# A causal mask moved from a VectorE addition to a TensorE product with the identity

## The chip, the core and the metric

The kernel runs on one core of a Trainium2 chip. The metric is device time in microseconds (us) for one execution; a median over several executions is given, and one further execution is profiled. Five engines work side by side: TensorE (PE in the profile, its weight loads PEld), VectorE (DVE), ScalarE (ACT), GpSimd (POOL) and SyncE (SP), each with an instruction stream of its own, and they wait for each other through semaphores. Scores and other products are made in eight banks of PSUM, B[0] to B[7], of 128 partitions x 512 fp32 values each.

## What is computed

The input x has 8 sequences of 256 tokens with 256 features. Three blocks follow each other: half of a mixture-of-experts FFN is added to x, then a latent attention, then the same FFN again. The attention, cut to what matters:

```
scores = einsum('bhqd,bhkd->bhqk', q_full, k_full) * scale      # 16 heads, 256 x 256
scores = where(key > query, -inf, scores)
attn   = softmax(scores, axis=-1)
out    = einsum('bhqk,bhkd->bhqd', attn, v)
x      = x + out.reshape(...) @ w_o.T
```

## The kernel before, in words

The attention stage handles one sequence b after the other, and for each of them four groups gi of four heads (HG = 4). One pair (b, gi) is called a pass here, with c = 4 b + gi; there are 32 passes. Sequences 1 to 6 run in a hardware loop of two sequences a turn, the first and the last stand outside it (pairs, line 428). A sequence has two tiles of 128 queries and two of 128 keys.

In a pass the scores are made in three units, one bank each. Unit 0 (B[0]) has the first 128 queries against the first 128 keys for four heads, 4 x 128 columns, as fp32 products of qt0 and kt0 (line 788). Units 1 and 2 (B[1], B[2]) have the second 128 queries against all 256 keys for two heads each, 2 x 256 columns; each head is three fp32r products of high and low parts (split3, lines 420 to 422). The first 128 columns of a head in units 1 and 2 need no mask; the last 128 do, and in unit 0 every head's 128 do. The mask is one 128 x 128 tile, 0 on and below the diagonal and -1e30 above it, the same for all heads.

The order on each engine is written out by hand in `sequence` and keeps to a software pipeline in which the next pass's queries are made while this pass's softmax runs:

- PE: a piece of the next sequence's latents (gi = 1: transpose_x; 2: down_projections, fp32r products of wqa; 3: transpose_latents), scores of units 0, 1, 2, queries of pass c + 1 for both tiles (ten fp32r products of 512 columns, lines 420 to 422, 765 and 766), head outputs of pass c - 1 (lines 811 and 814), transposes of the next queries' tile 0 (line 772), transposes of probabilities of unit 0 (line 803), transposes of the next queries' tile 1, output projection of pass c - 1 (wvo with oth and otl), transposes of probabilities of units 1 and 2.
- DVE: maxima of units 0, 1, 2 (each: addition of the mask, line 1578, then a negated maximum over the keys into nmax, line 1579), reciprocals of the sums (1584), rotation of the next queries (1564 to 1566), in pass 2 rotation of the keys, low part otl of the head outputs (helper, 1168), low part of the next queries.
- ACT: exponentials of unit 0 (one ACTIVATE a head with its sum read out after it, line 1070), copies of the two query tiles out of their banks into qsb (line 1055), exponentials of units 1 and 2, high part oth of the head outputs (line 1087), further copies.
- POOL: the probabilities times the reciprocals (line 1797) and the sum of the rotated queries in qsb (line 1791), in the order unit 0, both query tiles, units 1 and 2.

A `Link` is DVE's helper for two dependent instructions of its own: it raises the semaphore v_link and waits for it; `per` is the number of links in a sequence. In the first sequence DVE also adds the first FFN's gathered rows to x (`combine`, three tiles a pass), each behind a DMA of its own.

Of the kernel before, what the change touches and what calls it, by code (L numbers as in the profile page):

```python
# [8 lines left out]
F32R = mybir.dt.float32r  # L9
I32 = mybir.dt.int32  # L10
U32 = mybir.dt.uint32
ALU = mybir.AluOpType
# [3 lines left out]
P = 128  # L16
HID = 256
KH = HID // P
NSEQ, SEQ = 8, 256
# [6 lines left out]
NHG = NH // HG  # L26
# [59 lines left out]
def build(nc, d, out):  # L86
    with ExitStack() as ctx:
        def sb(name, shape, dt=F32, c=ctx):
            return c.enter_context(nc.sbuf_tensor(name, shape, dt))

        def sem(name):
            return ctx.enter_context(nc.semaphore(name))
# [10 lines left out]
        wqa_l = sb("wqa_l", [P, KH, QA], F32R)  # L103
        ident = sb("ident", [P, P])
        mask = sb("mask", [P, P])
        before = sb("before", [P, P], F32R)
        ones = sb("ones", [P, P], F32R)
        small = sb("small", [P, NSMALL])
# [60 lines left out]
        th = [sb(f"th{i}", [P, 3, 2, P], F32R, c=apart) for i in range(2)]  # L169
        tl = [sb(f"tl{i}", [P, 3, 2, P], F32R, c=apart) for i in range(2)]  # L170
        rt2 = sb("rt2", [P, 2, HG, DR], c=apart)
        kt0 = [sb(f"kt0{i}", [P, P], c=apart) for i in range(2)]
        qt0 = sb("qt0", [P, HG, P], c=apart)
# [89 lines left out]
        B = [ctx.enter_context(nc.psum_tensor(f"B{i}", [P, 512], F32)) for i in range(8)]  # L263
# [7 lines left out]
        sp_id = sem("sp_id")  # L271
# [146 lines left out]
        def split3(mm, out_, lh, ll, rh, rl, start, stop, **kw):  # L418

            mm(out_, lh, rh, start=start, stop=False, **kw)  # L420
            mm(out_, lh, rl, start=False, stop=False, **kw)  # L421
            return mm(out_, ll, rh, start=False, stop=stop, **kw)  # L422
# [125 lines left out]
        def _(pe):  # L548
            mm, tr = nc.tensor.matmul, nc.tensor.transpose
# [186 lines left out]
            def attention():  # L736
# [38 lines left out]
                def queries_read(c, j):  # L775
                    if j == 0:
                        pe.wait_ge(a_qt, 2 * c + 1)
                    else:
                        pe.wait_ge(v_qt, c + 1)

                def scores(c, u, par):
                    j, heads, nk = (0, range(4), 1) if u == 0 else (1, range(2 * u - 2, 2 * u), 2)
                    queries_read(c, j)
                    if not (isinstance(c, int) and c == 0):
                        pe.wait_ge(a_e, 3 * c - 2 + u)
                    for i, h in enumerate(heads):
                        if u == 0:
                            last = mm(B[0][:, i * P:(i + 1) * P], qt0[:, h, :], kt0[par][:, :], start=True, stop=True)  # L788
                            continue
                        last = split3(mm, B[u][:, i * nk * P:(i + 1) * nk * P], qth[:, h, :], qtl[:, h, :],  # L790
                                      th[par][:, 2, :, :], tl[par][:, 2, :, :], True, True)
                    last.then_inc(t_s, 1)

                def transpose_probs(c, u):
# [55 lines left out]
                def sequence(b, par, first, last):  # L850
                    for gi in range(NHG):
# [5 lines left out]
                        for u in range(NUNIT):  # L857
                            scores(c, u, par)
# [33 lines left out]
                c = NHG * NSEQ - 1  # L892
# [269 lines left out]
        def _(dve):  # L1162
            V = nc.vector
            link = Link(dve, v_link)
# [20 lines left out]
            def low_xt(f, t):  # L1185
                T = f * NT + t
                dve.wait_ge(a_xh, T + 1)
                if T >= 2:
                    dve.wait_ge(t_u, T - 1)
                minus(xl[t % 2][:, :, :], B[6 + t % 2][:, 0:HID].rearrange("p (k n) -> p k n", k=KH),  # L1190
                      xh[t % 2][:, :, :]).then_inc(v_xl, 1)
# [13 lines left out]
            def ffn(f):  # L1205
# [3 lines left out]
                def variances_of(i):  # L1209
                    ts = slice(2 * i, 2 * i + 2)  # L1210
                    if f == 0 and i in (1, 3):
                        dve.wait_ge(sp_x1 if i == 1 else sp_x2, 16)
                    for j in range(2):
                        V.bn_stats(st6[:, j, :], x[:, 2 * i + j, :]).then_inc(v_link, 1)
                    link.n += 2
                    dve.wait_ge(v_link, link.base + link.n)
                    dve.sem_inc(v_turn, 1)
                    for j in range(2):
                        V.bn_aggr(mv[:, 2 * i + j, :], st6[:, j, :]).then_inc(v_link, 1)
                    link.n += 2  # L1220
                    dve.wait_ge(v_link, link.base + link.n)
                    V.tensor_scalar(ve[:, ts], mv[:, ts, 1], LN_EPS, None, ALU.add)
                    V.tensor_scalar(nm[:, ts], mv[:, ts, 0], -1.0, None, ALU.mult).then_inc(v_st, 1)
# [6 lines left out]
                def low_weights(name):  # L1230
                    high_done(dve, name)
                    if name == "sd":
                        w = SHARED_CHUNKS[2][1]
                        minus(wsd_l[:, 0:2, :], wsd_raw[:, 0:2, :], wsd_h[:, 0:2, :])
                        minus(wsd_l[0:w, 2, :], wsd_raw[0:w, 2, :], wsd_h[0:w, 2, :]).then_inc(v_wl, 1)
                    else:
                        raw, hi, lo = weight(name)
                        minus(lo, raw, hi).then_inc(v_wl, 1)
# [6 lines left out]
                def sigmoid(b):  # L1245
                    a, z, n = span(b)
                    dve.wait_ge(a_en, R0 + b + 1)
                    link(V.tensor_scalar(sg[:, a:z, :], en[:, a:z, :], 1.0, None, ALU.add))
                    link(V.reciprocal(sg[:, a:z, :], sg[:, a:z, :]))
# [8 lines left out]
                def ties(b):  # L1258

                    a, z, n = span(b)  # L1260
                    ge = cge[:, 0:n, :, :]
                    link(V.tensor_tensor(ge, ge, tri8.unsqueeze(1).broadcast_to([P, n, NE, NE]), ALU.mult))
                    dve.wait_ge(v_gt, R0 + b + 1)
                    link(V.tensor_tensor(ge, ge, cgt[:, 0:n, :, :], ALU.max))
# [84 lines left out]
                if f == 0:  # L1349
                    variances_of(0)  # L1350
                    variances_of(1)
                    low_xt(f, 0)
                    low_weights("gate")
                    low_weights("up")
                    variances_of(2)
                    variances_of(3)
                    dve.wait_ge(sp_c, 2 * 16)
                    V.tensor_scalar(before[:, :], mask[:, :], -1.0, None, ALU.is_lt)
                    V.tensor_scalar(ones[:, :], mask[:, :], 1.0, None, ALU.is_lt)
                for t in range(NT):  # L1360
                    if t + 1 < NT:
                        low_xt(f, t + 1)
                    if f == 0 and t < 4:
                        variances_of(4 + t)
                    if f == 1 and t == 0:
                        variances_of(7)
                    for b, (a, z) in enumerate(BATCHES):
                        if t == z:
                            sigmoid(b)
                        if t == z + 1:  # L1370
                            ties(b)
                        if t == z + 2:
                            chosen(b)
                        if t == z + 3:
                            positions(b)
                    middle(t)
                    for b, (a, z) in enumerate(BATCHES):
                        if t == z:
                            compare(b)
                        if t == z + 1:  # L1380
                            counted(b)
                        if t == z + 2:
                            weights_of_picks(b)
                        if t == z + 3:
                            slots(b)
                    if f == 0 and t in (4, 9, 10, 15):
                        low_weights({4: "sd", 9: "qa", 10: "e00", 15: "wa"}[t])

                last_b = len(BATCHES) - 1
                for i in (4, 7):  # L1390
                    last = V.memset(B[i][96:P, 2 * P:3 * P], 0.0)
                last.then_inc(v_zero, 1)
                n = DOWNS_FIRST[f]
# [104 lines left out]
            def attention():  # L1498
# [74 lines left out]
                def maxima(c, u):  # L1573
                    dve.wait_ge(t_s, 3 * c + u + 1)
                    nh = 4 if u == 0 else 2
                    s_ = B[u][:, :].rearrange("p (h n) -> p h n", h=nh)
                    diag = s_ if u == 0 else s_[:, :, P:SEQ]
                    link(V.tensor_tensor(diag, diag, mask[:, :].unsqueeze(1).broadcast_to([P, nh, P]), ALU.add))  # L1578
                    V.tensor_reduce(nmax[:, u, 0:nh], s_, AX.X, ALU.max, negate=True).then_inc(v_m, 1)  # L1579

                def reciprocals(c, u):
# [53 lines left out]
                rotate_queries(0)  # L1635
                low_queries(0)
                start = linked[0] + link.n
                per = 5 + 3 * NHG

                def sequence(b, par, first, last):  # L1640
                    link.at(b * per + start)
# [249 lines left out]
```

## Time and profile before

| | |
|---|---|
| three runs | 846.27, 847.05, 848.31 us; median 847.05 |
| profiled execution | 847.42 us |
| its span, first to last instruction | 845.6 us |
| mean granted TensorE clock | 0.938 |
| busy: PE, PEld, DVE, ACT, POOL | 693.2, 605.2, 565.2, 461.0, 354.0 us |
| the attention stage | about 225 to 655 us of the span |

How to read it: the busy times are of the whole span and overlap. A matmul's end in the trace is modelled, so two matmuls in a row are compared by their starts. Line numbers (L1578) are those of the code above. The name on the right of an arrow is what was read; "x4" is a count of instructions put together; in brackets stands the engine's idle time before an instruction and what ended it.

### The profile page before, as it was taken

How to read it: one execution, taken by the hardware profiler on the slowest of the kernel's cores; microseconds unless marked ns; L12 is line 12 of the kernel's file. 1: busy time of each engine (PE TensorE's matmuls, PEld its weight loads, DVE VectorE, ACT ScalarE, POOL GpSimd, SP SyncE). 2: the span in 40 equal slices, each digit the busy share in tenths (PEclk: the TensorE clock that was granted, in tenths of full speed). 3: DMA queues.
4: the chain of work that ended last, by engine and by line, in shares of the span. 5: the costliest groups of instructions: out<-in, count | busy, mean ns of one | idle time of the engine just before them, and what ended most of it. 6: DMA issues, size and time to landing. Idle time of an engine off the chain costs nothing.

```text
span 845.6 us, 17065 instructions
## 1 busy us (share of the span) xinstructions
PE 693.2 (82%) x4582; PEld 605.2 (72%) x4582; DVE 565.2 (67%) x1737; ACT 461.0 (55%) x1466; POOL 354.0 (42%) x456
## 2 busy tenths in 40 slices
PE   4786879997678669798889979888898988499991
PEld 4686769987466548677767867776776877399981
DVE  5876757785555756777776677677673658277765
ACT  4772236664244446676676767567665561166650
POOL 1664625553122233443452444345242066155545
PEclk9896989999799689999999999999999999599996
DMA  9315449533201100000000000000000524244428
GB/s 336 133 67 241 158 116 270 154 121 131 76 19 56 38 26 1 1 2 2 0 0 0 0 0 0 0 0 0 0 1 1 200 84 141 89 124 130 130 87 289
DMA packets 39094, 68.13 MB, mean 81 GB/s; under 512 B 9792, under 2 KB 27680, under 8 KB 37216
## 3 DMA queue, kind: packets, MB, share of 16 engines
q1 hardware_dynamic: 32208, 48.15, 18.1%
q0 software_dynamic: 6816, 19.15, 6.0%
q8 instruction: 32, 0.52, 0.3%
q14 instruction: 38, 0.31, 0.1%
HBM read 41.85 MB, written 28.63 MB: 83 GB/s over the span
## 4 chain that ended last, share of the span: by engine, by line
PE 30%; issue 30%; POOL 16%; DVE 9%; DMA 6%; ACT 6%; SPq 1%; POOLq 0%; DVEq 0%; ACTq 0%
PE B L420 8%; PE B L422 6%; PE B L421 6%; POOL prob L1797 6%; POOL xs_d L1722 5%; POOL qsb L1791 3%; PE B L652 2%; DMA yg_first<-yt_d 2%; ACT prob L1070 1%; PE B L772 1%; DMA small<-in_small 1%; DMA yt_d<-yb,dest 1%; PE B L695 1%; PE B L694 1%; PE B L677 1%
## 5 line engine op out<-in xcount | busy, mean ns | idle before, releaser
L1797 POOL TENSOR_TENSOR prob<-prob,rcp 128x512 f32<-128x512 f32 x96 | 98.8, 1043 | 191.1 <-DVE rcp L1584 191.1
L1070 ACT ACTIVATE prob<-B,nmax 128x128 f32<-128x128 f32 (+1 forms) x256 | 104.8, 429 | 75.3 <-DVE nmax L1579 75.3
L1754 POOL DMA_INDIRECT yt_d<-yb,dest x78 | 77.2, 990 | 88.4 <-ACT yb L1002 77.9
L1722 POOL DMA_INDIRECT xs_d<-xn,slot x64 | 64.5, 1008 | 66.1 <-DVE slot L1299 36.6
L772 PE MATMUL B<-ident,qsb 128*128 128x128 f32 x256 | 41.2, 285 | 37.9 <-POOL qsb L1791 37.9
L1579 DVE TENSOR_REDUCE nmax<-B 128x2 f32<-128x512 f32 (+1 forms) x96 | 66.4, 692 | 3.3
L772 PEld LDWEIGHTS B<-ident,qsb 128*128 128x128 f32 x256 | 29.8, 146 | 51.6 <-issue 51.5
L1578 DVE TENSOR_TENSOR B<-B,mask 128x256 f32<-128x256 f32 (+1 forms) x96 | 49.3, 513 | 21.0 <-PE B L788 21.0
L420 PE MATMUL B<-we_h,rxh 128*128 x156 | 59.8, 383 | 3.6 <-DVE rxl L1168 1.9
L420 PE MATMUL B<-gs_h,xh 128*128 128x352 f32 (+1 forms) x128 | 47.8, 374 | 17.4 <-DVE xl L1168 13.9
L1168 DVE TENSOR_TENSOR rxl<-B,rxh 128x256 fp32r<-128x256 f32 x78 | 33.1, 425 | 37.6 <-ACT rxh L982 37.3
L803 PE MATMUL B<-ident,prob 128*128 128x128 f32 x384 | 55.3, 282 | 2.2 <-POOL prob L1797 2.0
L1081 ACT COPY pt<-B 128x256 f32<-128x256 f32 x64 | 24.4, 382 | 59.2 <-PE B L803 59.2
L1070 ACT ACTIVATION_READ_ACCUMULATOR prob<-B,nmax 128x1 f32 x256 | 54.6, 213 | 0.0
L989 ACT ACTIVATE rsilu<-B 128x176 f32<-128x176 f32 x78 | 24.8, 318 | 50.6 <-PE B L422 50.6
L420 PE MATMUL B<-wvo_h,oth 128*128 128x256 f32 x128 | 41.0, 320 | 13.2 <-DVE otl L1168 12.9
L422 PE MATMUL B<-we_h,rxl 128*128 x156 | 51.7, 332 | 0.0
L421 PE MATMUL B<-we_l,rxh 128*128 x156 | 51.7, 331 | 0.0
L1791 POOL TENSOR_TENSOR qsb<-qsb,rt 128x256 f32<-128x256 f32 x64 | 45.3, 728 | 9.7 <-DVE rt L1566 9.7
L803 PEld LDWEIGHTS B<-ident,prob 128*128 128x128 f32 x384 | 46.0, 146 | 3.0 <-POOL prob L1797 2.5
L1002 ACT ACTIVATE yb<-B,sel 128x256 f32<-128x256 f32 x78 | 37.1, 476 | 19.5 <-PE B L695 17.7
L652 PE MATMUL B<-ident,xs 128*128 128x128 f32 x156 | 31.6, 286 | 17.6 <-DMA xs<-xs_d 17.6
(231 smaller groups left out, 2406.1 us busy)
## 6 DMA issues: line engine op xcount, KB each, us to landing
xs<-xs_d SPq DMA_DIRECT2D x78, 136.0 KB
yg_first<-yt_d SPq DMA_DIRECT2D x16, 256.0 KB, 2.5
yg<-yt_d SPq DMA_DIRECT2D x16, 256.0 KB, 4.4
we_raw<-in_we SPq DMA_DIRECT2D x4, 704.0 KB, 10.8
xs_d<-in_padrows SPq DMA_DIRECT2D x16, 136.0 KB
keep_d<-web SPq DMA_DIRECT2D x2, 1024.0 KB, 9.4
wo_raw<-in_wo SPq DMA_DIRECT2D x2, 1024.0 KB, 5.1
web<-keep_d SPq DMA_DIRECT2D x2, 1024.0 KB, 11.1
```

Of the source, the lines that this page charges most:

```text
L420: mm(out_, lh, rh, start=start, stop=False, **kw)
L421: mm(out_, lh, rl, start=False, stop=False, **kw)
L422: return mm(out_, ll, rh, start=False, stop=stop, **kw)
L772: last = tr(B[6 + j][:, h * P:(h + 1) * P], qsb[:, j, h, :], ident[:, :])
L803: last = tr(B[PROB_BANK[u]][:, i * P:(i + 1) * P], prob[:, u, src * P:(src + 1) * P], ident[:, :])
L1070: last = fn(prob[:, u, i * w:(i + 1) * w], B[u][:, i * w:(i + 1) * w], ACT.Exp, bias=nmax[:, u, i:i + 1], accum_out=rsum[:, u, i:i + 1])
L1578: link(V.tensor_tensor(diag, diag, mask[:, :].unsqueeze(1).broadcast_to([P, nh, P]), ALU.add))
L1579: V.tensor_reduce(nmax[:, u, 0:nh], s_, AX.X, ALU.max, negate=True).then_inc(v_m, 1)
L1722: G.indirect_dma_start(out=xs_d[:, :], out_offset=bass.IndirectOffsetOnAxis(slot[:, t, j:j + 1], 0), in_=xn[:, t, :], in_offset=None).then ...
L1754: G.indirect_dma_start(out=yt_d[:, :], out_offset=bass.IndirectOffsetOnAxis(dest[:, s % 4:s % 4 + 1], 0), in_=yb[:, s % NY, :], in_offset= ...
L1791: G.tensor_tensor(qsb[:, j, :, KVL:P], qsb[:, j, :, KVL:P], rt2[:, j, :, :], ALU.add).then_inc(g_q, 1)
L1797: G.tensor_tensor(place, place, rcp[:, u, 0:nh].unsqueeze(2).broadcast_to([P, nh, 512 // nh]), ALU.mult).then_inc(g_n, 1)
```

## The change

A product of the identity with the mask is the first product into each bank of scores: it starts the accumulation group on the columns that the mask covers, with the mask tile repeated for each head as the moving operand. All products of the scores then add to it (start=False). The addition on DVE and its link go, so a sequence has 5 links instead of 5 + 3 x 4. Mask and identity are copied once to fp32r tiles by DVE, before the first FFN's loop over tiles. In `scores` the wait for the queries' copies (queries_read) now stands behind the new product, the wait for the exponentials that last read the bank ahead of it.

```diff
+        mask_r = sb("mask_r", [P, P], F32R)
+        ident_r = sb("ident_r", [P, P], F32R)
...
                 def scores(c, u, par):
                     j, heads, nk = (0, range(4), 1) if u == 0 else (1, range(2 * u - 2, 2 * u), 2)
-                    queries_read(c, j)
                     if not (isinstance(c, int) and c == 0):
                         pe.wait_ge(a_e, 3 * c - 2 + u)
+
+                    nh = len(heads)
+                    diag = B[u][:, :].rearrange("p (h n) -> p h n", h=nh)[:, :, (nk - 1) * P:nk * P]
+                    mm(diag, ident_r[:, :], mask_r[:, :].unsqueeze(1).broadcast_to([P, nh, P]), start=True, stop=False,
+                       skip_group_check=True)
+                    queries_read(c, j)
                     for i, h in enumerate(heads):
                         if u == 0:
-                            last = mm(B[0][:, i * P:(i + 1) * P], qt0[:, h, :], kt0[par][:, :], start=True, stop=True)
+                            last = mm(B[0][:, i * P:(i + 1) * P], qt0[:, h, :], kt0[par][:, :], start=False, stop=True,
+                                      skip_group_check=True)
                             continue
                         last = split3(mm, B[u][:, i * nk * P:(i + 1) * nk * P], qth[:, h, :], qtl[:, h, :],
-                                      th[par][:, 2, :, :], tl[par][:, 2, :, :], True, True)
+                                      th[par][:, 2, :, :], tl[par][:, 2, :, :], False, True,
+                                      skip_group_check=True)
                     last.then_inc(t_s, 1)
...
                     V.tensor_scalar(ones[:, :], mask[:, :], 1.0, None, ALU.is_lt)
+                    V.tensor_copy(mask_r[:, :], mask[:, :])
+                    dve.wait_ge(sp_id, 16)
+                    V.tensor_copy(ident_r[:, :], ident[:, :])
...
                     s_ = B[u][:, :].rearrange("p (h n) -> p h n", h=nh)
-                    diag = s_ if u == 0 else s_[:, :, P:SEQ]
-                    link(V.tensor_tensor(diag, diag, mask[:, :].unsqueeze(1).broadcast_to([P, nh, P]), ALU.add))
                     V.tensor_reduce(nmax[:, u, 0:nh], s_, AX.X, ALU.max, negate=True).then_inc(v_m, 1)
...
-                per = 5 + 3 * NHG
+                per = 5
```

## Rows read from the trace of the kernel before

**Rows 1.** Grouped lines, shapes apart, 400 to 600 us: busy us, mean ns | idle before.

```profile
L772 PE MATMUL B<-ident,qsb 128*128 128x128 f32 x128 | 19.6, 276 | 14.9 <-POOL qsb L1791 14.9
L1578 DVE TENSOR_TENSOR B<-B,mask 128x256 f32<-128x256 f32 x34 | 14.4, 422 | 0.0
L421 PEld LDWEIGHTS B<-tl,qth 128*128 128x128 f32 x64 | 12.2, 190 | 0.0
L1578 DVE TENSOR_TENSOR B<-B,mask 128x512 f32<-128x512 f32 x17 | 11.8, 694 | 10.5 <-PE B L788 10.5
```

**Rows 2.** Timeline of PE, a pass with gi = 0: start us, duration us, instruction.

```profile
459.08 1.06 PE L788 MATMUL B<-kt,qt 128*128 128x128 f32 x8
459.89 0.37 PE L420 MATMUL B<-th,qth 128*128 128x256 f32 x1
460.09 0.28 PE L421 MATMUL B<-tl,qth 128*128 128x256 f32 x1
...
461.35 0.39 PE L420 MATMUL B<-wq_h,th 128*128 128x512 f32 x1
...
463.41 0.39 PE L766 MATMUL B<-wq,tl 128*128 128x512 f32 x1
...
467.30 0.38 PE L420 MATMUL B<-wvo_h,oth 128*128 128x256 f32 x1
```

**Rows 3.** Timelines of ACT and DVE in the same pass.

```profile
463.84 0.37 ACT L1055 COPY qsb<-B 128x256 f32<-128x256 f32 x1 [0.35 <-PE B L766]
...
466.56 0.69 DVE L1168 TENSOR_TENSOR otl<-B,oth 128x512 fp32r<-128x512 f32 x1 [0.31 <-ACT oth L1087]
```

**Rows 4.** Timeline of PE, the pass with gi = 1 behind it.

```profile
470.15 1.06 PE L788 MATMUL B<-kt,qt 128*128 128x128 f32 x8
...
474.56 0.39 PE L766 MATMUL B<-wq,tl 128*128 128x512 f32 x1
...
478.49 0.36 PE L420 MATMUL B<-wvo_h,oth 128*128 128x256 f32 x1
```

**Rows 5.** Timelines of ACT and PE, the pass with gi = 2.

```profile
487.39 0.38 ACT L1055 COPY qsb<-B 128x256 f32<-128x256 f32 x1 [0.36 <-PE B L766]
...
489.38 0.63 PE L772 MATMUL B<-ident,qsb 128*128 128x128 f32 x4 [0.59 <-POOL qsb L1791]
...
492.82 0.38 PE L420 MATMUL B<-wvo_h,oth 128*128 128x256 f32 x1 [1.94 <-DVE otl L1168]
```

**Rows 6.** Timelines of PE and ACT, two passes with gi = 3.

```profile
447.45 1.06 PE L788 MATMUL B<-kt,qt 128*128 128x128 f32 x8
...
456.69 0.36 PE L420 MATMUL B<-wvo_h,oth 128*128 128x256 f32 x1
...
495.88 1.06 PE L788 MATMUL B<-kt,qt 128*128 128x128 f32 x8
...
500.20 0.37 ACT L1070 ACTIVATE prob<-B,nmax 128x128 f32<-128x128 f32 x1 [2.12 <-DVE nmax L1579]
...
501.59 0.66 ACT L1055 COPY qsb<-B 128x256 f32<-128x256 f32 x2
...
505.51 0.36 PE L420 MATMUL B<-wvo_h,oth 128*128 128x256 f32 x1
```

**Rows 7.** Timeline of DVE, first pass of the second sequence.

```profile
314.15 0.17 DVE L1584 RECIPROCAL rcp<-rsum 128x4 f32<-128x4 f32 x1
```

**Rows 8.** Timeline of DVE before the first FFN's loop over tiles.

```profile
15.97 0.23 DVE L1358 TENSOR_SCALAR before<-mask 128x128 fp32r<-128x128 f32 x1 [1.49 <-DMA small<-in_small]
```

**Rows 9.** Windows: stretch, length, busy us of each engine, granted clock, DMA.

```profile
444.00:446.00 2.00, 2.00 (x11) 2.00 (x11) 0.95 (x3) 0.14 (x1) 0.00 (x0) 0.50 0.00 0
494.00:496.00 2.00, 2.00 (x21) 2.00 (x20) 1.00 (x4) 1.01 (x4) 0.00 (x0) 1.00 0.00 0
```

**Rows 10.** Timeline of POOL, unit 0's probabilities of two passes with gi = 3.

```profile
453.56 1.04 POOL L1797 TENSOR_TENSOR prob<-prob,rcp 128x512 f32<-128x512 f32 x1 [11.65 <-DVE rcp L1584]
502.38 1.04 POOL L1797 TENSOR_TENSOR prob<-prob,rcp 128x512 f32<-128x512 f32 x1 [10.42 <-DVE rcp L1584]
```

## The prediction

> **What bounds the kernel now.** I read the page first, for where the time lies, then the windows and the grouped lines of the attention stage, then the timelines of PE, ACT and DVE for one whole sequence, and last the list of waits. The stage makes 32 passes (8 sequences, numbered 0 to 7, of 4 passes, called pass 0 to 3 after their gi), one after the other through scores, maxima, exponentials, reciprocals, probabilities, transposes and projection. VectorE adds the mask three times in a pass: one addition of 0.694 us and two of 0.422 [rows 1], 1.54 us together. That looks like a gift, because VectorE stands between the scores and the exponentials. PE waits too: 14.9 us in 16 passes for GpSimd's sum of the queries, which comes late because the maxima came late [rows 1].
>
> The question is which wait ends last, so I follow one pass. Pass 0: the scores start at 459.08, the queries of the next pass run from 461.35 to 463.80 (463.41 + 0.39), and the output projection starts at 467.30 [rows 2]. So the queries end 4.72 us after the pass began and the projection follows 3.50 us later. What fills these 3.50 us? ACT's stream is: four exponentials of unit 0, copy of query tile 0, copy of query tile 1, then units 1 and 2, then oth. The second copy starts at 463.84 after 0.35 us of waiting for PE's last query matmul; DVE's otl at 466.56 had waited 0.31 us for ACT, and PE's projection takes otl [rows 3]. The ring is thus PE (scores, queries), ACT (copy, eight instructions of exponentials and their sums, oth), DVE (otl), PE. The additions do not lie on it: ACT had already finished unit 0 and stood waiting for PE.
>
> Pass 1 is balanced: from 470.15 the queries end (474.56 + 0.39) after 4.80 us and the projection starts at 478.49, 8.34 after the start and 3.54 after the queries [rows 4]. In pass 2 ACT's second copy again waits 0.36 us for PE, and PE waits 1.94 us for otl, which on DVE stands behind the rotation of the keys [rows 5]. Only in pass 3 are the maxima themselves late, since DVE first makes the low parts of the latents: ACT gets its maximum at 500.20, 4.32 us after the pass began, copies at 501.59, and the projection starts 9.63 us in [rows 6]. In the two sequences with a lowered clock that distance was 9.24 (447.45 to 456.69) [rows 6].
>
> **The change part by part.** *Removed:* 96 additions on DVE with the links that waited for them, 0.694 + 2 x 0.422 = 1.54 us a pass. *Added:* three fp32r products a pass on PE, 512, 256 and 256 columns, each with a weight load; two copies of 128x128 on DVE before the first FFN stage. *Moved:* the wait for the queries stands behind the product; nothing else is queued behind it, and the wait for the exponentials that free the bank, now first, is for the pass before, long done. No DMA and no other queue changes.
>
> Price of the products. In a run of 256-column fp32r products the starts are 0.115 us apart (460.09 to 461.35, eleven steps), of 512 columns 0.229 (461.35 to 463.41, nine steps); the first fp32r product after fp32 ones takes 0.20 to the next start, 0.085 more [rows 2]. Unit 0's product stands behind fp32 transposes and costs 0.229 + 0.085 = 0.31; units 1 and 2 cost 0.115 each, as unit 1 had its 0.085 before. Sum 0.54 us; in pass 2, where fp32r projections stand ahead, 0.46. That the second change back to fp32 costs nothing is my choice. Bounds: 0.46 everywhere if the switch hides, 0.63 if a second 0.085 is paid.
>
> PE has no gap ahead of the scores in passes 0 to 3, so all of it is paid before the queries end.
> - Pass 0, and the last sequence, which repeats it: ACT's second copy waits 0.54 longer, and all behind it. Sequences 2 to 6 and three passes of sequence 7: 8 x 0.54 = +4.3.
> - Pass 1: 4.80 + 0.54 + 3.50 = 8.84 against 8.34, six times: 6 x 0.50 = +3.0.
> - Pass 2: six times 0.46 = +2.8. The otl stall stays; DVE's early maxima end in more waiting for ACT.
> - Pass 3: the maximum comes 0.70 earlier (3.62 after the start), the exponentials take 501.59 - 500.20 = 1.39 and the first copy about 0.3, so ACT is ready at about 5.3; the queries, whose own short wait for those low parts is covered by the products, end at 4.72 + 0.54 = 5.26. Both meet; with 3.50 the projection starts at 8.78. Against 9.63 that is -0.85, four times, and against 9.24 -0.45, twice: -4.3.
> - The last pass has no queries behind it: 0.70 less on DVE, 0.31 more on PE: -0.4.
> - The first sequence is ruled by DVE's chain of residual additions and their loads. Passes 1 and 3 wait there for PE's queries, pass 0 for PE's weight products: nothing. Pass 2 saves the first addition, -0.7. Pass 0 of sequence 1 saves between that and all three, as the reciprocal, at 314.15 [rows 7], stands behind all maxima: 0.70 to 1.54, I take -1.1.
> - The two copies: a like instruction on the mask takes 0.23 us [rows 8], and xl, for which PE waits, is next in line: between nothing, if the stage hides them, and 0.46; I take +0.3.
>
> Sum: 4.3 + 3.0 + 2.8 - 4.3 - 0.4 - 0.7 - 1.1 + 0.3 = +3.9 us. The profiled execution took 847.42, so 851.3; the median of the three runs is 0.37 lower, which makes it 850.9. I say 851.0.
>
> A weight load of this shape takes 0.190 us [rows 1], more than the 0.115 between two starts, so loads run beside products. The Trainium skill (TensorE: Matmul & The Clock Gate, Part 3, "What overlaps and what doesn't") says that a load overlaps running matmuls only when it goes to another row group, and all 128 rows are used here. The rows contradict that. By the load figure of the same page of the Trainium skill (section LDWEIGHTS, columns / 1.2, which gives an estimate of 107 ns) three exposed loads in 26 passes would add 8.3 us and the sum would be 859.6.
>
> **The rivals.**
> - *Faster: the stall before the transposes was the bound.* PE's 14.9 us in 16 passes are 0.93 a pass. If the earlier maxima remove them and nothing behind replaces them, each of 26 passes gains 0.93 - 0.54 = 0.39: -10.1; with the single terms (-0.4 - 0.7 - 1.1 + 0.3) -12.0, so 835.4. It decides as soon as ACT's second copy does not wait for PE's last query matmul. For it: the size of the stall. Against it: that copy waits already, by 0.35 and 0.36 us [rows 3, 5]. Chance 0.12.
> - *The clock falls oftener.* In pass 2 PE idles 0.59 us for the sum and then 1.94 for otl [rows 5]. In two of six sequences the granted clock then went to 0.50, the 1.2 GHz level, where another sequence kept 1.00 [rows 9], and GpSimd's idle time up to the next pass was 11.65 instead of 10.42, 1.23 us more [rows 10]. With the sum earlier the two idle times become one of 2.5 us. If all six sequences fall: 4 x 1.23 = +4.9, 856.2. Against it: the 1.94 were mostly survived. Chance 0.16.
> - *No change.* If the switch costs nothing (20 x 0.085 = -1.7) and the two falls of the clock are gone (-2.5), 3.9 becomes -0.3: 847.1. Chance 0.18.
> - *Weight loads are exposed:* 26 x 3 x 0.190 = 14.8 more, 866.1. Against it the starts 0.115 apart [rows 2]. Chance 0.04.
>
> **How the numbers follow.** The forecast has 0.50. Up to about 0.2% (1.7 us) can't be told from no change: the three runs spread over 0.24%. The forecast, the clock and the exposed loads are slower: 0.70; no change 0.18; faster 0.12. The range takes in the no-change case, both bounds of the products' cost (-1.7 with 0.46 everywhere, 26 x 0.085 = +2.2 with 0.63) and the clock's falls: 846.5 to 857. Left out are the faster rival and the exposed loads, 0.16.
>
> **What would show it.** Right: DVE's busy time falls by about 49 us, PE's rises by some 15; ACT's wait before the second query copy grows from 0.35 to about 0.9 in passes 0 and 2 and appears in passes 1 and 3; the wait for the sum before the transposes vanishes; the wait for otl grows; scores to projection is 8.76, 8.84 and 8.78 in passes 0, 1 and 3. Wrong: the projection starts within 8.2 us of the scores in pass 0; or starts of the products further apart than 0.31 and 0.115; or more falls of the clock in pass 2 than two.

## The result and the profile after

The changed kernel takes 855.57 us (median of five executions, 852.13 to 856.05) against 847.05 (846.27 to 848.88) on the same chip: a ratio of 1.0072, 95% interval 1.0052 to 1.0091. That is 0.7% slower, 4.6 us more than the forecast of 851.0 and inside the range. The profiled execution took 855.57, its span is 853.4 us, so the spans differ by 7.8.

The page's busy times:

```profile
PE 711.8 (83%) x4678; PEld 620.5 (73%) x4678; DVE 529.2 (62%) x1643; ACT 462.7 (54%) x1466; POOL 358.5 (42%) x456
```

VectorE has 36.0 us less to do, PE 18.6 us more, and the kernel is slower: VectorE's time was cheap and PE's was not. The grouped lines of 400 to 600 us say where PE waits (columns as in [rows 1]); first a line of before that stands beside [rows 1], then three of after:

```profile
L420 PE MATMUL B<-wvo_h,oth 128*128 128x256 f32 x64 | 19.8, 310 | 8.0 <-DVE otl L1168 7.8
```
```profile
L422 PE MATMUL B<-wvo_h,oth 128*128 128x256 f32 x64 | 20.3, 317 | 14.7 <-DVE otl L1177 14.7
L774 PE MATMUL B<-ident,qsb 128*128 128x128 f32 x128 | 20.2, 280 | 1.3 <-POOL qsb L1801 1.3
L790 PEld LDWEIGHTS B<-mask_r,ident_r 128*128 128x128 f32 x48 | 9.3, 193 | 0.0
```

The 14.9 us for GpSimd's sum [rows 1] are down to 1.3, but much of the wait only moved a few microseconds on: before the output projection PE waits 14.7 us for otl instead of 7.8. The two waits together went from 22.7 to 16.0 us in 16 passes, 0.42 a pass, a little less than the products add. Pass by pass, in a sequence without a fall of the clock, PE idled 0.52, 0.84, 0.59 + 1.94 and 1.90 us before and 0.59, 0.58, 0.17 + 2.13 and 0.61 after: the wait moved whole in pass 0, nearly whole in pass 2, and shrank in passes 1 and 3. Pass 0 of before had it here:

```profile
465.75 0.63 PE L772 MATMUL B<-ident,qsb 128*128 128x128 f32 x4 [0.52 <-POOL qsb L1791]
```

The same pass as in [rows 2], PE's timeline after:

```profile
461.21 1.03 PE L812 MATMUL B<-ident,prob 128*128 128x128 f32 x8
462.00 0.48 PE L790 MATMUL B<-mask_r,ident_r 128*128 128x512 f32 x1
462.32 1.05 PE L795 MATMUL B<-kt,qt 128*128 128x128 f32 x8
463.13 0.36 PE L790 MATMUL B<-mask_r,ident_r 128*128 128x256 f32 x1
463.33 0.28 PE L422 MATMUL B<-th,qth 128*128 128x256 f32 x1
...
464.03 0.28 PE L790 MATMUL B<-mask_r,ident_r 128*128 128x256 f32 x1
464.15 0.28 PE L422 MATMUL B<-th,qth 128*128 128x256 f32 x1
...
466.91 0.39 PE L768 MATMUL B<-wq,tl 128*128 128x512 f32 x1
...
470.80 0.39 PE L422 MATMUL B<-wvo_h,oth 128*128 128x256 f32 x1 [0.58 <-DVE otl L1177]
...
473.57 0.47 PE L790 MATMUL B<-mask_r,ident_r 128*128 128x512 f32 x1
```

The products start 0.32, 0.20 and 0.12 us ahead of what follows them. From the first product to the projection it is 8.80 us (8.22 in [rows 2]), and to the next pass's first product 11.57, where the scores of [rows 2] and [rows 4] are 11.07 apart. ACT and DVE in that pass, to be laid beside [rows 3]; the last two rows of ACT are of pass 3 of the same sequence:

```profile
466.19 0.37 ACT L1064 COPY qsb<-B 128x256 f32<-128x256 f32 x1 [0.47 <-PE B L768]
467.34 0.37 ACT L1064 COPY qsb<-B 128x256 f32<-128x256 f32 x1 [0.77 <-PE B L768]
...
504.90 0.37 ACT L1079 ACTIVATE prob<-B,nmax 128x128 f32<-128x128 f32 x1 [1.38 <-DVE nmax L1589]
...
506.96 0.37 ACT L1064 COPY qsb<-B 128x256 f32<-128x256 f32 x1 [0.29 <-PE B L768]
```
```profile
470.05 0.69 DVE L1177 TENSOR_TENSOR otl<-B,oth 128x512 fp32r<-128x512 f32 x1 [0.31 <-ACT oth L1096]
```

The early maximum lets ACT end unit 0 earlier and wait longer for PE's queries: 0.47 us before the first copy and 0.77 before the second, instead of 0.35 before the second alone. In pass 3 its wait for the maximum is 1.38 us instead of 2.12 [rows 6]. Passes 2 and 3 on PE, and the granted clock between them (columns of the windows as in [rows 9]):

```profile
486.52 0.39 PE L790 MATMUL B<-mask_r,ident_r 128*128 128x512 f32 x1
...
497.04 0.39 PE L422 MATMUL B<-wvo_h,oth 128*128 128x256 f32 x1 [2.26 <-DVE otl L1177]
...
501.62 0.48 PE L790 MATMUL B<-mask_r,ident_r 128*128 128x512 f32 x1
...
510.42 0.38 PE L422 MATMUL B<-wvo_h,oth 128*128 128x256 f32 x1 [0.35 <-DVE otl L1177]
```
```profile
496.00:498.00 2.00, 0.96 (x8) 0.96 (x9) 1.97 (x9) 0.00 (x0) 0.04 (x1) 0.99 0.00 0
498.00:500.00 2.00, 2.00 (x12) 2.00 (x11) 1.21 (x5) 0.00 (x0) 0.00 (x0) 0.50 0.00 0
```

PE's two idle times of pass 2, 0.59 and 1.94 us [rows 5], have become one of 2.26, and behind it the clock is at 0.50, the 1.2 GHz level. In sequences 1 to 6 this happens four times (near 349, 449, 499 and 551 us); before it happened twice (near 445 and 545).

A ruler for whole sequences is the start of unit 0's probabilities on POOL in passes 0, 1, 2, 3 and 0 again. First a sequence of before in which the clock stays up (its pass 3 starts at 502.38 [rows 10]), then one of after:

```profile
463.89 1.04 POOL L1797 TENSOR_TENSOR prob<-prob,rcp 128x512 f32<-128x512 f32 x1 [3.46 <-DVE rcp L1584]
...
475.36 1.04 POOL L1797 TENSOR_TENSOR prob<-prob,rcp 128x512 f32<-128x512 f32 x1 [7.07 <-DVE rcp L1584]
...
487.51 1.04 POOL L1797 TENSOR_TENSOR prob<-prob,rcp 128x512 f32<-128x512 f32 x1 [1.20 <-DVE rcp L1584]
...
512.71 1.04 POOL L1797 TENSOR_TENSOR prob<-prob,rcp 128x512 f32<-128x512 f32 x1 [3.45 <-DVE rcp L1584]
```
```profile
366.21 1.04 POOL L1807 TENSOR_TENSOR prob<-prob,rcp 128x512 f32<-128x512 f32 x1 [2.89 <-DVE rcp L1594]
...
377.94 1.04 POOL L1807 TENSOR_TENSOR prob<-prob,rcp 128x512 f32<-128x512 f32 x1 [6.31 <-DVE rcp L1594]
...
390.64 1.04 POOL L1807 TENSOR_TENSOR prob<-prob,rcp 128x512 f32<-128x512 f32 x1 [0.69 <-DVE rcp L1594]
...
405.78 1.04 POOL L1807 TENSOR_TENSOR prob<-prob,rcp 128x512 f32<-128x512 f32 x1 [9.31 <-DVE rcp L1594]
...
415.44 1.04 POOL L1807 TENSOR_TENSOR prob<-prob,rcp 128x512 f32<-128x512 f32 x1 [2.79 <-DVE rcp L1594]
```

Before: 11.47, 12.15 and then 25.20 over passes 2 and 3, together 48.82. After: 11.73, 12.70 and 24.80, together 49.23 (the other sequence of after without a fall of the clock, the last of the six, has 24.63 over passes 2 and 3). With a fall the distance over passes 2 and 3 is 26.32 and 26.43 before and 26.15 to 26.31 after, so a fall costs some 1.2 us before and 1.5 after.

### The profile page after: what moved, and what is told of

It reads as the page before. It is cut to its first block, busy times and chain, and to the rows that moved or that the text cites. A ratio compares the mean times of both kernels' runs of the same rounds, so it can differ in the third digit from the quotient of the medians.

```text
span 853.4 us, 17046 instructions
## 1 busy us (share of the span) xinstructions
PE 711.8 (83%) x4678; PEld 620.5 (73%) x4678; DVE 529.2 (62%) x1643; ACT 462.7 (54%) x1466; POOL 358.5 (42%) x456
## 4 chain that ended last, share of the span: by engine, by line
PE 52%; issue 13%; ACT 11%; DVE 9%; POOL 7%; DMA 6%; SPq 1%; ACTq 0%; POOLq 0%; DVEq 0%
PE B L422 13%; PE B L424 10%; PE B L423 10%; ACT prob L1079 6%; POOL xs_d L1732 5%; PE B L812 3%; PE B L795 2%; PE B L654 2%; DVE otl L1177 2%; DMA yg_first<-yt_d 2%; PE B L768 2%; PE B L767 2%; PE B L790 1%; PE B L734 1%; ACT oth L1096 1%
## 5 line engine op out<-in xcount | busy, mean ns | idle before, releaser
L1589 DVE TENSOR_REDUCE nmax<-B 128x2 f32<-128x512 f32 (+1 forms) x96 | 63.9, 687 | 31.9 <-PE B L795 28.0
L422 PE MATMUL B<-gs_h,xh 128*128 128x352 f32 (+1 forms) x128 | 46.7, 365 | 19.0 <-DVE xl L1177 14.9
L422 PEld LDWEIGHTS B<-wvo_h,oth 128*128 128x128 f32 x128 | 24.9, 194 | 32.7 <-DVE otl L1177 32.7
```

## The experiments

Each row of this table is explained below; "before" is a median on the same chip in the same batch.

| kernel | us | before | ratio, 95% interval |
|---|---|---|---|
| no_mask | 838.47 | 849.67 | 0.9894, 0.9861 to 0.9927 |
| both | 862.87 | 849.67 | 1.0158, 1.0121 to 1.0195 |
| double | 863.12 | 849.67 | 1.0177, 1.0147 to 1.0208 |
| rot_before | 838.65 | 849.49 | 0.9872, 0.9851 to 0.9893 |
| rot_after | 839.70 | 849.67 | 0.9900, 0.9865 to 0.9935 |
| order_before | 862.67 | 849.49 | 1.0156, 1.0136 to 1.0176 |
| order_after | 844.00 | 849.49 | 0.9937, 0.9920 to 0.9954 |
| all_before | 846.52 | 847.86 | 0.9979, 0.9959 to 0.9999 |
| all_after | 830.96 | 849.49 | 0.9779, 0.9762 to 0.9796 |
| split_before | 836.10 | 847.86 | 0.9861, 0.9820 to 0.9903 |
| split_after | 824.72 | 847.86 | 0.9727, 0.9689 to 0.9764 |

**What the additions cost and what the products cost.** *no_mask* is the kernel before without the additions and without a product; its scores are not masked.

```diff
-                    link(V.tensor_tensor(diag, diag, mask[:, :].unsqueeze(1).broadcast_to([P, nh, P]), ALU.add))
...
-                per = 5 + 3 * NHG
+                per = 5
```

> The kernel before without the additions of the mask and without any product: the scores stay unmasked. Theory of the ring (PE's queries, ACT's copies and exponentials, oth, otl, projection): in passes 0, 1 and 2 nothing changes, as ACT waits for PE's queries anyway (scores to projection 8.2, 8.3 and 10.2 us); in pass 3 that distance falls from 9.6 to about 8.2, worth 6 x 1.2 at most; with the first sequence (-1.8) and the last pass (-0.7) the time falls by 7 to 10 us, to 837 to 840. Rival, the stall before the transposes: all of its 0.93 us in 26 passes goes, with the single terms 26 us, to about 821.

It took 838.47: the ring's forecast. Passes 0 and 1 kept their distances (11.46 and 12.06 against 11.47 and 12.15), the last sequence too (10.62 each), and passes 2 and 3 went from 25.20 to 24.09. So additions of 1.54 us a pass were free in pass 0, nearly free in pass 1, and cost about 1.1 us over passes 2 and 3: by the starts of the scores 0.28 in pass 2 (12.97 against 13.25) and 0.89 in pass 3 (11.13 against 12.02). PE's idle time moves here as it does in the changed kernel: 0.58 us for otl in pass 0, none for the sum. ACT's copies waited 31 times for PE's queries between 340 and 650 us, 16.9 us in all, against 14 times and 5.2 before; the waits of *before* and then of *no_mask* (total, times, longest):

```profile
ACT qsb L1055 <- PE B L766: 5.2, 14, 0.4
```
```profile
ACT qsb L1055 <- PE B L766: 16.9, 31, 0.8
```

*both* is the changed kernel with the additions put back behind the products, so that the mask is added twice.

```diff
+                    diag = s_ if u == 0 else s_[:, :, P:SEQ]
+                    link(V.tensor_tensor(diag, diag, mask[:, :].unsqueeze(1).broadcast_to([P, nh, P]), ALU.add))
...
-                per = 5
+                per = 5 + 3 * NHG
```

> The changed kernel with the additions on VectorE kept as well (the mask counts twice where it hides a key, which changes no probability). Theory of the ring: the products are paid in full in passes 0, 1 and 2, 8 x 0.5 + 6 x 0.5 + 6 x 0.46 = 9.8 us, and are hidden in pass 3, where the maxima are late: 857 against 847. Rival: the products fill PE's stall before the transposes and cost nothing beside the kernel before, 847.

It took 862.87, above either forecast but on the ring's side: removing the additions did not make the change slow, and putting them back costs some 7 us more (1.0158 against 1.0072). By the starts of the first products passes 0 and 1 take 11.56 and 12.96 us, as in the changed kernel: with the products there, the additions cost nothing in these passes. The last sequence has 11.11 us a pass, again as in the changed kernel and 0.49 over before. The clock fell in four of six sequences here as well, which the forecast of 857 did not count; of the 16.1 us by which the span is longer than before's, 4.0 stand outside the attention stage.

*double* issues each product twice, the second with start=False.

```diff
+                    mm(diag, ident_r[:, :], mask_r[:, :].unsqueeze(1).broadcast_to([P, nh, P]), start=False, stop=False,
+                       skip_group_check=True)
```

> The changed kernel with every product of identity and mask issued twice (the mask counts twice). The second set needs no switch of type: 0.229 + 2 x 0.115 = 0.46 us a pass. Theory of the ring: all of it lies ahead of the queries' end in 26 passes, 26 x 0.46 = 12.0 us more than the changed kernel, some 867. If weight loads were exposed, 3 x 0.19 x 26 = 14.8 us more than that, 882. If the products hid behind something, 855.

It took 863.12, between the forecasts for hidden products (855) and for 0.46 us a pass (867), and far from that for exposed loads (882). In the last sequence a pass takes 11.62, again 0.50 more. PE's timeline shows that no load stands between two products:

```profile
429.85 0.28 PE L790 MATMUL B<-mask_r,ident_r 128*128 128x256 f32 x1
429.97 0.27 PE L792 MATMUL B<-mask_r,ident_r 128*128 128x256 f32 x1
```

The starts are 0.12 us apart, and a load takes 0.193. What kept the sum under 867 is that the clock did not fall in pass 2 of any of sequences 1 to 6, though PE idles up to 2.27 us for otl in pass 2 here too: four falls of some 1.5 us less, against 26 times 0.50 more.

**The stall for otl in pass 2.** *rot_after* and *rot_before* move the rotation of the keys from behind the reciprocals to between the maxima of units 0 and 1, so that otl isn't behind it on DVE.

```diff
                             if u == 0 and gi == 2 and not last:
                                 squares_eps(b + 1)
+                                rotate_key(b + 1)
...
-                        if gi == 2 and not last:
-                            rotate_key(b + 1)
```

> The changed kernel with the rotation of the keys on VectorE moved from behind the last reciprocal to between the maxima of units 0 and 1 of pass 2, out of the way of otl. Theory: pass 2's projection comes about 1.7 us earlier, six times: -10; PE's idle time of 2.3 us ahead of it falls to under 1 us, and if that idle time is what lowers the clock, the four lowered stretches go as well: 4 x 1.2 = -4.9. So 841 on the whole, 845 if the clock falls as often as before. Rival: the latents, or the queries' rotation that now stands behind it, become the next wait of the same length: no change, 855.

> The kernel before with the rotation of the keys moved between the maxima of units 0 and 1 of pass 2. VectorE has no idle time there with the additions still on it: the last maximum, the reciprocal and GpSimd's sum come 2.4 us later, and the projection starts at about the same time as now, only behind the transposes' stall instead of otl: 847 to 849. If VectorE's time were free there without the change as well, 10 us less: 837.

The changed kernel came to 839.7, a little better than forecast: 24.72 us over passes 2 and 3 became 23.06 (12.94 and 10.12), pass 1 lost 0.27, and the clock stayed at 1.00 in sequences 2 to 6 throughout. For the kernel before I had expected nothing, and it gained as much, 838.65: passes 2 and 3 went from 25.20 to 23.00, pass 1 lost 0.71, and its two falls were gone. So VectorE had room for the rotation with the additions as well, and with this move alone the change is worth nothing that can be told from noise (838.65 and 839.7; the intervals of the two ratios overlap).

**The order on ACT.** The ring goes through ACT's second query copy, which waits for PE. *order_after* and *order_before* put both copies behind the exponentials of unit 1.

```diff
                         exponentials(c, 0)
+                        exponentials(c, 1)
                         if not end:
                             copy_queries(c + 1)
-                        exponentials(c, 1)
                         exponentials(c, 2)
```

> The changed kernel with ACT's copies of the next queries moved behind the exponentials of unit 1 (order: unit 0, unit 1, both copies, unit 2). Theory of the ring: ACT does unit 1, about 0.9 us, in the time in which it waits for PE's queries; the distance from the queries' end to the projection falls from 3.5 us towards PE's own work between them, about 2.8, so scores to projection falls from 8.8 to 7.9 or 8.1 in passes 0, 1 and 3 and by 0.9 in pass 2: 26 x 0.7 to 0.9 = 18 to 23 us less than the changed kernel, 833 to 838. Rival: the sum of the queries on GpSimd, fed by copies that come a little later, is late instead, and nothing is won: 855.

> The same order of ACT in the kernel before. There unit 1's maximum comes 1.1 us later and the exponentials of unit 0 end 0.35 us before the queries do, so copies behind unit 1 come about 0.7 us later than now and GpSimd's sum with them: PE's stall before the transposes grows by what otl gains. Theory: 0 in passes 0 and 1, up to 0.7 us worse in pass 3: 847 to 851. If the order alone were the gain, 18 us less than the kernel before: 829.

The changed kernel gained, to 844.0, less than expected: by the starts of unit 0's probabilities pass 0 became 0.64 us shorter (11.09 against 11.73), pass 1 0.63, a pass of the last sequence 0.64 (10.48 against 11.12), and the clock fell in one sequence of six. Before lost, to 862.67, more than expected (one of its four executions took 1660 us, which nothing here explains; it is not in the ratio, and without it the median is 862.5). One row of PE in *order_before* and the windows behind it tell why:

```profile
461.08 0.63 PE L772 MATMUL B<-ident,qsb 128*128 128x128 f32 x4 [2.38 <-POOL qsb L1791]
```
```profile
462.00:464.00 2.00, 2.00 (x12) 2.00 (x11) 0.28 (x1) 1.43 (x3) 1.67 (x2) 0.50 0.00 0
```

With the additions the maximum of unit 1 is late, the copies now stand behind it, and the sum of the queries holds up the transposes of pass 3 for 2.38 us, where it was 1.90, with a fall of the clock in all six sequences. In the changed kernel that wait in pass 3 is 1.49 us, and it is what took back part of the gain: 12 waits for the sum, 10.0 us between 340 and 650.

**Both moves.** *all_after* and *all_before* have the rotation and the order moved.

> The changed kernel with both moves: ACT's copies behind unit 1, the rotation of the keys between the maxima. If the two waits are separate the gains add up to those of the two runs: 18 to 23 and 15 us less than the changed kernel, 818 to 823. If in pass 2 one wait hides behind the other, 6 x 0.9 = 5 us less of it, 823 to 828.

> The kernel before with both moves: the rotation of the keys between the maxima of units 0 and 1 of pass 2, and ACT's query copies behind the exponentials of unit 1. Theory (with the additions kept, the maximum of unit 1 comes so late that copies behind it make the sum of the queries the bound of the transposes in every pass; the rotation adds to that in pass 2): the order costs what it cost alone, some 2.05 us in pass 0 and 0.2 to 0.7 in passes 1 and 2, so 848 to 858 us, and the stall of PE for GpSimd's sum is above 35 us in 25 passes between 340 and 650. Rival (the moves gain in this kernel what they gain in the changed one, 9 us on top of the rotation's): 828 to 832.

830.96 for the changed kernel, above both of its forecasts (the order had given less than they took for it), and 846.52 for before, a little under its theory and far over the rival: the same two moves are worth 25 us with the mask on PE and next to nothing with it on VectorE. In *all_before* PE waits 25 times for the sum, 35.4 us.

*split_after* and *split_before* move the rotation and the second copy alone.

```diff
                         exponentials(c, 0)
                         if not end:
-                            copy_queries(c + 1)
+                            copy_queries(c + 1, 0)
                         exponentials(c, 1)
+                        if not end:
+                            copy_queries(c + 1, 1)
                         exponentials(c, 2)
...
-                def copy_queries(c):
-                    for j in range(2):
+                def copy_queries(c, *tiles):
+                    for j in tiles or range(2):
```

> The changed kernel with the rotation moved, and ACT in the order exponentials 0, copy of tile 0, exponentials 1, copy of tile 1, exponentials 2. Theory (what bounds is ACT's end: the second copy behind the queries, then unit 2, then oth and otl; the first copy's place does not matter as long as the second stands behind unit 1): 829 to 833 us, no change from 831 with both copies behind unit 1. Rival (with both copies behind unit 1 the rotation and the sum of tile 0 are the bound; DVE waits about 1 us for the first copy in each pass there): 820 to 826.

> The kernel before with the rotation moved and ACT in the order exponentials 0, copy of tile 0, exponentials 1, copy of tile 1, exponentials 2. Theory (the first copy keeps its place, so tile 0's sum is not later; unit 1 no longer waits for PE's queries, but its maximum comes late behind the additions, so ACT waits for that instead): 834 to 840 us, within a few us of 838.65 with the rotation moved alone. Rival A (the wait for the queries was all that bound this kernel): 826 to 831. Rival B (tile 1's copy behind the late unit 1 makes the sum of tile 1 the bound): 845 to 855.

824.72 and 836.1. For the changed kernel the rival was right: with both copies late the sum of tile 0 had still bound the transposes (14 waits of PE for it, 5.3 us), and with the first copy back in its place pass 3 to pass 0 went from 10.33 to 9.94. For before the theory held. The waits between 340 and 650 us (total, times, longest) of *split_before* and then *split_after*:

```profile
ACT prob L1070 <- DVE nmax L1581: 39.6, 25, 2.1
...
PE B L772 <- POOL qsb L1792: 25.0, 25, 1.5
```
```profile
ACT prob L1079 <- DVE nmax L1591: 24.4, 24, 1.4
...
ACT qsb L1064 <- PE B L768: 7.9, 18, 0.6
...
PE B L422 <- DVE otl L1179: 1.0, 1, 1.0
```

Here the additions are on the path at last: ACT waits 15 us more for the maxima and PE 25 us for the sum. From pass 3 on, a sequence takes 47.03 us with them (pass 3 10.32, pass 0 11.17, pass 1 12.86, pass 2 12.68) and 45.67 with the products (9.94, 11.09, 12.33, 12.31). In this order the same change makes the kernel 11.4 us faster. *split_after* is the fastest kernel of the study, 2.7% under before.

## Why the prediction was right, step by step

**The ring.** Right, and shown: without the additions passes 0, 1 and the last sequence don't move (no_mask), in pass 0 the stall before the transposes goes and comes back before the projection (0.52 and 0.58 us), and a gain appears only when ACT's second copy stops holding up unit 1: the changed kernel is the faster one of the order, all and split pairs, and not of the rot pair, where the copy stays. The rival "faster" named that as the point from which it decides. What the forecast had at nothing is the additions in pass 2, 0.28 us (no_mask).

**The price of the products.** By the distance from pass to pass it was forecast as 0.54 us in pass 0, 0.50 in pass 1, 0.46 in pass 2, and -0.85 in pass 3. In the sequence at 362 us the first products of passes 0, 1, 2, 3 and 0 start at 362.20, 373.76, 386.72, 400.31 and 411.43; in before the scores start at 459.08 [rows 2], 470.15 [rows 4], 482.63, 495.88 [rows 6] and 507.90. The differences are +0.49, +0.48, +0.34 and -0.90. The measured ones are 0.02 to 0.12 lower. The starts behind the products are 0.32, 0.20 and 0.12; the 0.20 of unit 1 is its switch, which the forecast had, as before, at the first product of the scores (0.20 in [rows 2], 0.12 now). A part of what was too high is the second switch: the eight fp32 transposes ahead of the product take 0.79 us to its start (461.21 to 462.00), where ahead of fp32 scores they took 0.88 (458.20 to 459.08 in before). What an fp32r product loses after fp32 work, that work gives back, and the 0.49 to 0.50 of pass 0 and of the last sequence lie between the lower bound of 0.46 and the 0.54. From scores to projection 8.76, 8.84 and 8.78 were forecast for passes 0, 1 and 3, and 8.80, 8.78 and 8.80 measured.

**The weight loads.** Hidden, as taken: 0.193 us for a load of the identity, 0.12 between the starts around it, and 0.50 us a pass more in double, where three exposed loads would have come on top. The rule of the Trainium skill (TensorE: Matmul & The Clock Gate, Part 3, "What overlaps and what doesn't") that would have exposed them does not hold for these products.

**The sum.** By the starts of unit 0's probabilities:

| stretch | forecast | measured |
|---|---|---|
| ahead of the stage | +0.3 | +1.0 |
| first sequence, pass 0 of sequence 1 | -1.8 | -1.5 |
| from there to pass 0 of sequence 7 | +4.2 | +5.4 |
| last sequence, three passes | +1.6 | +1.5 |
| behind the last probabilities | -0.4 | +1.3 |
| span | +3.9 | +7.8 |

The rows are rounded. The row from there to pass 0 of sequence 7 hides two errors. Without falls of the clock it is five times +0.26, six times +0.55 and six times 24.72 - 25.20 = -0.48 (24.72 is the mean of 24.80 and 24.63), +1.7 where I had +4.2. Falls make up the other 3.7: four of about 1.5 against two of about 1.2.

**The step that was mis-sized** is the clock. The forecast held the falls at two of six; "the clock falls oftener" stood beside it as a rival with 0.16, all six falling, 1.23 each, 856.2. Four fell, at 1.5 each; that more than two fell was one of the signs of being wrong that the prediction gave. 855.57 is nearer to that rival's number than to the forecast's. That the long wait for otl has to do with the falls is shown by rot_after, where it is gone and the clock stays up; that it is not enough for a fall is shown by double.

That the time still came within 4.6 us of the forecast is in part luck. By the table the attention stage without falls of the clock added 1.7 us where 4.0 were forecast, the further falls 3.7 where nothing was, and the stretches outside the stage 2.3 where -0.1 was. Nor does a kernel's clock repeat from one execution to the next: the five executions of the changed kernel have a mean granted clock of 0.936 in the two at 852.13 and 853.52 and of 0.932 in the three at 855.57 to 856.05, and the seven executions of before that were run with no_mask have 0.940 to 0.942 in the three up to 847.60 and 0.932 to 0.934 in the four from 849.67. In the thirteen run with split_after the two go together less closely, and where in the span the clock fell in the executions without a profile is not on record. A forecast that takes its falls from one profile takes one draw.

**The outer rows.** The two copies can't be the +1.0: among the twelve kernels other than the changed one the first probabilities start anywhere between 239.47 and 243.65 us, with and without the copies (split_after, which has them, is the earliest). Likewise the tail after the last start is 201.7 to 205.5 us in them, 202.3 before and 203.6 after. Both lie outside the attention stage, in the FFN stages for the most part; over the thirteen traces a longer tail goes with a lower granted clock in it (correlation -0.70), and what moves either is not shown.

**VectorE's busy time** fell by 36.0 us, not 49. The 96 additions that went were 49.3 us one by one; busy time counts overlapping instructions once, and I had added up single durations. The durations of all of DVE's instructions fell by 48.1 us (643.7 to 595.6); the time that they overlap fell with them, from 78.5 to 66.4, and that is the difference.

**The other signs.** PE's busy time rose by 18.6 us where some 15 were forecast. ACT's wait before the second copy went from 0.36 to 0.77 us in passes 0 and 2 and from 0.03 to 0.77 in pass 1, with 0.29 to 0.47 more before the first copy. In pass 3 without a fall ACT waits for neither, as forecast ("both meet"): it gets its maximum 3.67 us after the first product (403.98 and 400.31) where 3.62 were forecast. The 0.29 of the row shown above is a pass 3 behind a fall.

## What to carry to other kernels

Moving work from a half-idle engine's stall to a busy engine pays only where the stall is the last wait to end; find what stands next in the chain before you price the change: of a visible wait of 15 us half stood a few microseconds further on afterwards, and the new work took up the rest. Here the same edit made the kernel 0.7% slower, left it unchanged, or made it 1.4% faster, depending on where two other instructions stood, so an edit that loses is worth another look after the engine order has been adapted to it. A hand-written order is fitted to the waits that it has: when a change makes one result early, ask which copy, now waiting for another engine, should no longer stand in front of the work that this result feeds.

## What was not expected of the hardware

The clock does not follow the length of PE's longest idle time alone. With 2.13 to 2.27 us before the projection of pass 2 it fell in four of six sequences of the changed kernel and in none of six in double, and with 2.26 to 2.27 in one of six in no_mask. With 2.08 us it fell in four of six in both, with 2.07 in one of two in order_after, with 1.94 in two of six before. With 2.38 to 2.40 us in another place, ahead of the transposes of pass 3 (order_before), it fell in six of six; with 1.5 to 1.9 us there, in before, both and all_before, it did not fall behind any of these waits. In rot_after, rot_before, all_after, split_after and split_before, where the longest waits of PE in these sequences are 1.5 us or less, it did not fall. What else decides stays open.

A product that comes first into a bank in another type than the work ahead of it takes some 0.09 us longer to the next start (0.32 instead of 0.229 for 512 columns), and it starts 0.09 us earlier behind the fp32 transposes than fp32 scores did (0.79 instead of 0.88): a pass of the changed kernel switches between fp32 and fp32r twice more and pays next to nothing for it.
